# A diffusion-transformer block on one core: an attention head's sum turned by four float32 transposes in place of eight rounded products, its division moved to GpSimd

## The chip, the cores and the metric

The kernel runs on one core of one Trainium2 chip. The metric is the device time of one execution in microseconds (us); the time given for a kernel is the median over runs. A trace of one profiled execution shows every instruction of the five engines: TensorE (PE; its weight loads are listed apart as PEld), VectorE (DVE), ScalarE (ACT), GpSimd (POOL) and SyncE (SP), which issues DMAs.

## What is computed

One conditioned transformer block on x of shape (8, 512, 576) float32, with 16 heads of 36 features. The reference, cut to what matters:

```python
mods = (silu(c) @ ada_w + ada_b)[:, None, :]
m0, m1, m2, m3, m4, m5 = split(mods, 6)
y = layer_norm(x) * (1 + m1) + m0
q, k, v = split(y @ qkv_w + qkv_b, 3)                  # 16 heads of 36
attn = softmax(einsum('bhqd,bhkd->bhqk', q, k) / sqrt(36))
out = einsum('bhqk,bhkd->bhqd', attn, v)
x = x + m2 * (out.reshape(b, t, d) @ out_w + out_b)
y = layer_norm(x) * (1 + m4) + m3
x = x + m5 * (gelu(y @ w1 + b1) @ w2 + b2)
```

## The kernel before, in words

Everything is float32. A matrix product is made of products of float32r operands (a rounded float32 that TensorE multiplies in one pass): each operand is split into a rounded high part (`_hi`) and a rest (`_lo`), and hi x hi, hi x lo and lo x hi are added in PSUM. So most operands need a rounded copy, mostly on ScalarE, and a subtraction, mostly on VectorE.

The program has two parts. Part A is attention: a prologue, a loop over seven batches (`body(b, True)`), and the last batch written out apart (`body(B - 1, False)`). Part B is the MLP for all eight batches. Every engine has its own list of instructions in an order written out by hand, tied together by semaphores; nothing is scheduled automatically.

A batch of part A has 32 **units**, two for each head: an even unit takes the first 256 keys, an odd one the last 256. On TensorE a unit is: two products of scores for 256 keys and 512 queries into `sct` (L1381), then pieces of other work, then the product of the unit before with the values (`product`, L1332: four products into `pv`). ScalarE makes `e_f` = exp of `sct` (L787) and its rounded copy `e_hi` (L798). VectorE makes `e_lo` = e_f - e_hi (L1045): all 1024 columns in an even unit, the first 512 in an odd one; the other 512 of an odd unit are GpSimd's (L637).

The other work in a unit belongs to later batches and heads. In each group of four heads (8 units) the row maxima of the next group's scores are found: 16 score tiles `scs` (L1246, two or three in each of the first six units of a group, in two PSUM buffers) and VectorE's `rowmax` (L907), and four products that turn the maxima (L1255). The next batch's rows are normalised by VectorE in units 6 and 7 (L879, after GpSimd's `rstd`, L597 and L599) and transposed by TensorE from unit 8 on (L1238). Its projections run from unit 12 on: `project` (L1199; VectorE then makes the low part in `dense`, L893) and `project_v` (L1228; L899). GpSimd prepares the residual: `c_sb` for head 10 (L650) and one add to `xt` for each of heads 10 to 13 (L655).

The sum of a head is what the change touches. `v_sb` holds for each key and head the 36 high parts, the 36 low parts and a one (VW = 73 columns), so `pv` gets 73 rows for 512 queries: high sum, low sum and the softmax's denominator. For head h:
- `head_out` (ScalarE, unit 2h + 2): copies `pv` to SBUF twice, as float32 (`pv_f`, L751) and rounded (`pv_hi`, L752).
- GpSimd subtracts: `pv_lo` = pv_f - pv_hi (L645), after its e_lo of head h.
- `merge_head` (TensorE, unit 2h + 4): eight products (L1343), two for each 128 queries, with `pv_hi` and `pv_lo` as weights and a 73x38 matrix `merge` of zeros and ones on the moving side. It adds the two halves and turns the block, back into the same PSUM bank.
- `norm` (VectorE, unit 2h + 4): the reciprocal of the denominators (`rden`, L990), a wait for it, and the product into `attn` (L992). The product of head h + 2 waits for it (`o_done`), as it uses the same bank.

After unit 31 TensorE does the last projections, the merges of heads 14 and 15, and then, when VectorE has also copied the last 64 columns of `attn` (L1080), the transposes of `attn` (L1434) and the output projection (L1450).

Of the kernel before, what the change touches and what calls it, by code (L numbers as in the profile page):

```python
# [25 lines left out]
H, HD = 16, 36  # L26
# [12 lines left out]
VW = 2 * HD + 1  # L39
MW = HD + 2  # L40
# [117 lines left out]
def conditioned_block(nc, x, cond_t, wqk, bqk, wv, bv, wo, bo, w1, b1, w2, b2, ada_w, ada_b, out):  # L158
# [21 lines left out]
    merge_f = lay.tile("merge_f", [VW, MW])  # L180
    merge = lay.tile("merge", [VW, MW], F32R)
# [24 lines left out]
    pv_hi = lay.tile("pv_hi", [VW, 2, T], F32R)  # L206
    pv_at = lay.at
    pv_lo = lay.tile("pv_lo", [VW, 2, T], F32R)
    stacks_at = lay.at
    lay.at = pv_at  # L210
    pv_f = lay.tile("pv_f", [VW, 2, T])
    qs, ks = [], []
# [126 lines left out]
    pvhi_done = sem("pvhi_done")  # L339
    pvlo_done = sem("pvlo_done")  # L340
# [40 lines left out]
    def _(sp):  # L381
# [102 lines left out]
        sp.wait_ge(s_const, 11)  # L484
# [4 lines left out]
        sp.wait_ge(s_const, 12)  # L489
# [103 lines left out]
    def _(pool):  # L593
# [16 lines left out]
        pool.wait_ge(s_const, 7)  # L610

        pool.affine_select(out=merge_f[:, 0:HD], in_=merge_f[:, 0:HD], compare_op=ALU.not_equal, fill=1.0,
                           base=0, pattern=[[-1, HD]], channel_multiplier=1).then_inc(s_const, 1)
        pool.wait_ge(s_const, 8)
        pool.affine_select(out=merge_f[:, :], in_=merge_f[:, :], compare_op=ALU.not_equal, fill=1.0,
                           base=-HD, pattern=[[-1, MW]], channel_multiplier=1).then_inc(s_const, 1)
# [71 lines left out]
    def _(act):  # L688
# [57 lines left out]
        def head_out(b, h):  # L746
# [4 lines left out]
            act.activation(pv_f[:, h % 2, :], pv[h % 2][0:VW, :], ACT.Copy)  # L751
            act.activation(pv_hi[:, h % 2, :], pv[h % 2][0:VW, :], ACT.Copy).then_inc(pvhi_done, 1)  # L752
# [111 lines left out]
    def _(dve):  # L864
# [113 lines left out]
        dve.wait_ge(s_const, 13)  # L978
# [48 lines left out]
        def body(b, has_next):  # L1027
# [51 lines left out]
            dve.wait_ge(o_done, b * (H + 1) + H)  # L1079
# [483 lines left out]
```

## Time and profile before

| what | value |
|---|---|
| device time, median of 3 runs | 2403.59 us (2400.38 to 2409.96) |
| profiled execution: its span, first to last instruction | 2390.3 us |
| median of the runs less that span | 13.3 us |
| busy: TensorE, VectorE, ScalarE, GpSimd | 2213.0, 1213.3, 1091.9, 556.7 us |
| mean granted clock of TensorE | 0.960 of 2.4 GHz |
| chain that ended last | TensorE 65%, issue 17%, VectorE 7%, GpSimd 5%, ScalarE 3% |

The profiled execution's own time is not listed apart; its span and the 13.3 us that the median has around such a span stand for it. Part A fills the first 1430 us or so, part B the rest. A busy TensorE includes overlapping products, so its busy share is high even where it waits a little; the start times of its instructions say more. "Idle before" is the time for which an engine stood still before an instruction, with what released it. The chain is followed back from the last instruction, at each step to what released it.

### The profile page before, as it was taken

To read this page: it belongs to the slowest core of one execution; us is meant where nothing else is said; L and a number is where in the kernel's file an instruction comes from. 1 tells how busy PE (TensorE), PEld (TensorE's weight loads), DVE (VectorE), ACT (ScalarE), POOL (GpSimd) and SP (SyncE) were. 2 spreads that over 40 slices of the span, in tenths; PEclk is the share of its full clock that TensorE was granted. 3 is DMA by queue.
4 is the path that set the end of the run, shared out by engine and by line. 5 is a ranking of instruction groups with operands and counts; after the bars stand their busy time and mean duration, and the time that the engine had idled before them with its cause. 6 is when DMAs were issued, how large, how long until landed. Compare 5 with 4: busy or idle time off the path is not lost.

```text
span 2390.3 us, 35570 instructions
## 1 busy us (share of the span) xinstructions
PE 2213.0 (93%) x12220; PEld 1837.7 (77%) x12220; DVE 1213.3 (51%) x2004; ACT 1091.9 (46%) x1467; POOL 556.7 (23%) x416
## 2 busy tenths in 40 slices
PE   5879989989899899898998889999999999999998
PEld 2457867767777678677776568898989898989897
DVE  3477588586675875876767752322222222221211
ACT  2167476476574774764756743322232323232321
POOL 0033334234333343343333420110101010101010
PEclk8999999999999999999999669999999999999999
DMA  8423323333242323223324311110101010101010
GB/s 263 130 77 121 105 91 104 98 102 105 80 125 82 104 95 122 93 84 109 102 91 141 93 62 60 50 61 11 59 10 59 10 59 10 59 10 59 11 39 20
DMA packets 117975, 189.33 MB, mean 79 GB/s; under 512 B 33402, under 2 KB 33402, under 8 KB 117164
## 3 DMA queue, kind: packets, MB, share of 16 engines
q1 hardware_dynamic: 117812, 187.30, 24.3%
q8 instruction: 85, 1.39, 0.2%
q14 instruction: 78, 0.64, 0.1%
HBM read 129.99 MB, written 56.74 MB: 78 GB/s over the span
## 4 chain that ended last, share of the span: by engine, by line
PE 65%; issue 17%; DVE 7%; POOL 5%; ACT 3%; SPq 1%; DMA 1%; POOLq 0%; DVEq 0%; ACTq 0%
PE mm L1199 25%; PE pv L1499 9%; PE pv L1332 6%; PE scs L1502 5%; PE sct L1502 5%; PE scs L1246 3%; PE sct L1381 3%; PE pv L1343 2%; PE mm L1228 2%; POOL e_lo L637 2%; DVE xt L879 1%; DVE rowmax L907 1%; POOL pv_lo L645 1%; PE mm L1450 1%; POOL xt L661 1%
## 5 line engine op out<-in xcount | busy, mean ns | idle before, releaser
L1123 DVE TENSOR_TENSOR h_lo<-g_f,h_hi 128x512 fp32r<-128x512 f32 x144 | 106.0, 736 | 680.8 <-ACT h_hi L847 680.8
L844 ACT ACTIVATE g_f<-mm,b_sb 128x512 f32<-128x512 f32 x144 | 99.2, 689 | 674.2 <-PE mm L1199 674.1
L907 DVE TENSOR_REDUCE rowmax<-scs 128x1 f32<-128x512 f32 x512 | 340.1, 684 | 101.6 <-PE scs L1246 100.6
L1045 DVE TENSOR_TENSOR e_lo<-e_f,e_hi 128x1024 fp32r<-128x1024 f32 (+1 forms) x256 | 321.9, 1257 | 80.1 <-ACT e_hi L798 80.1
L787 ACT ACTIVATE e_f<-sct 128x1024 f32<-128x1024 f32 x256 | 261.4, 1021 | 149.9 <-PE sct L1381 149.2
L645 POOL TENSOR_TENSOR pv_lo<-pv_f,pv_hi 73x512 fp32r<-73x512 f32 x128 | 170.5, 1332 | 552.7 <-ACT pv_hi L752 552.7
L1199 PE MATMUL mm<-z_hi,w_hi 128*128 128x512 f32 x720 | 283.0, 393 | 7.1 <-DVE z_lo L1024 6.5
L1199 PE MATMUL mm<-z_lo,w_hi 128*128 128x512 f32 x720 | 281.9, 391 | 0.0
L1499 PE MATMUL pv<-w_piece,h_hi 128*128 128x256 f32 x1024 | 280.6, 281 | 0.4 <-DVE h_lo L1123 0.4
L798 ACT ACTIVATE e_hi<-e_f 128x1024 fp32r<-128x1024 f32 x256 | 270.8, 1058 | 7.1
L1246 PE MATMUL scs<-ks,qs 108*128 108x512 f32 x512 | 211.8, 441 | 55.2 <-DVE rowmax L907 55.2
L1199 PE MATMUL mm<-z_hi,w_lo 128*128 128x512 f32 x576 | 224.2, 389 | 0.0
L637 POOL TENSOR_TENSOR e_lo<-e_f,e_hi 128x512 fp32r<-128x512 f32 x128 | 185.0, 1445 | 133.4 <-ACT e_hi L798 133.4
L1499 PEld LDWEIGHTS pv<-w_piece,h_hi 128*128 128x128 f32 x1024 | 195.5, 191 | 7.8 <-issue 2.1
L1381 PE MATMUL sct<-qs,ks 110*128 110x512 f32 x512 | 174.3, 423 | 25.3 <-issue 10.0
L1332 PE MATMUL pv<-e_lo,v_sb 128*73 128x512 f32 x512 | 174.2, 421 | 15.5 <-DVE e_lo L1045 15.0
L1332 PE MATMUL pv<-e_hi,v_sb 128*73 128x512 f32 x512 | 172.2, 419 | 1.2 <-DVE attn L992 1.0
L1246 PEld LDWEIGHTS scs<-ks,qs 108*128 108x128 f32 x512 | 100.8, 199 | 92.1 <-DVE rowmax L907 76.9
L597 POOL TENSOR_TENSOR rstd<-moments,eps_half 128x4 f32<-128x4 f32 x16 | 3.3, 203 | 710.2 <-DVE moments L873 710.2
L1199 PEld LDWEIGHTS mm<-z_hi,w_hi 128*128 128x128 f32 x720 | 135.7, 188 | 34.6 <-DVE z_lo L1024 9.5
L1381 PEld LDWEIGHTS sct<-qs,ks 110*128 110x128 f32 x512 | 102.1, 203 | 66.9 <-issue 33.8
L1199 PEld LDWEIGHTS mm<-z_lo,w_hi 128*128 128x128 f32 x720 | 135.2, 188 | 22.9
(152 smaller groups left out, 4839.9 us busy)
## 6 DMA issues: line engine op xcount, KB each, us to landing
qk_scr<-dense SPq DMA_DIRECT2D x72, 512.0 KB, 2.8
qs<-qk_scr SPq DMA_DIRECT2D x192, 144.0 KB
ks<-qk_scr SPq DMA_DIRECT2D x192, 144.0 KB
xt<-in_x SPq DMA_DIRECT2D x64, 288.0 KB, 3.8
x<-xt SPq DMA_DIRECT2D x32, 288.0 KB, 2.2
raw_b<-in_w SPq DMA_DIRECT2D x8, 1152.0 KB, 5.3
xn<-x SPq DMA_DIRECT2D x32, 288.0 KB, 5.8
xr<-x SPq DMA_DIRECT2D x32, 288.0 KB, 5.5
```

The lines of the kernel that those rows point to most:

```text
L637: pool.tensor_tensor(e_lo[:, 1, T:], e_f[:, 1, T:], f32(e_hi[:, 1, T:]), ALU.subtract).then_inc(elo_pool, 1)
L645: pool.tensor_tensor(pv_lo[:, h % 2, :], pv_f[:, h % 2, :], f32(pv_hi[:, h % 2, :]), ALU.subtract).then_inc(pvlo_done, 1)
L787: act.activation(e_f[:, unit % 2, :].rearrange("p (k t) -> p k t", k=2), sct[:, :, :], ACT.Exp, scale=SCALE).then_inc(sct_free, 1)
L798: act.activation(e_hi[:, unit % 2, :], e_f[:, unit % 2, :], ACT.Copy).then_inc(ehi_done, 1)
L907: dve.tensor_reduce(rowmax[:, t, q * HQ + i:q * HQ + i + 1], scs[:, tile % 2, :], AX_X, ALU.max).then_inc(scs_free, 1)
L1045: dve.tensor_tensor(e_lo[:, unit % 2, cols], e_f[:, unit % 2, cols], f32(e_hi[:, unit % 2, cols]), ALU.subtract).then_inc(elo_done, 1)
L1199: last = pe.matmul(acc, w(k), y(k), start=(k == 0 and n == 0), stop=(k == NK - 1 and n == 1))
L1246: pe.matmul(scs[:, tile % 2, :], qs[q % 2][0:3 * HD, i, t * P:(t + 1) * P], ks[q % 2][0:3 * HD, i, :], start=True, stop=True).then_inc(scs ...
L1332: last = pe.matmul(pv[h % 2][0:VW, :], v_sb[:, 2 * pair + kk, h, :], e[:, unit % 2, kk * T:(kk + 1) * T], start=(pair == 0 and kk == 0 and ...
L1381: last = pe.matmul(sct[:, kk, :], ks[par][:, h % HQ, kt * P:(kt + 1) * P], qs[par][:, h % HQ, :], start=True, stop=True)
L1499: pe.matmul(pair, lhs[:, j % 2, toks], w2_part(j, rhs)[:, 0:YA], start=(j == 0 and n == 0 and t % 2 == 0), stop=(j == NJ - 1 and n == 2), ...
L1502: last = pe.matmul(y_own[t][:, 0:YB], lhs[:, j % 2, toks], w2_part(j, rhs)[:, YA:D], start=(j == 0 and n == 0), stop=(j == NJ - 1 and n == 2))
```

## The change

ScalarE copies the head's sum once, as float32. TensorE turns it with four plain transposes (the data as weights, a unit matrix of 74 columns on the moving side), so high and low sums and the denominator stand side by side for each query, 80 columns apart for the four groups of 128 queries. VectorE takes the reciprocal and adds the two halves by a reduction over pairs that reads 2 x 36 columns, into `o_sum` (four buffers in turn), with no wait between the two. GpSimd multiplies `o_sum` by the reciprocal into `attn`, three heads later, after its e_lo; for heads 14 and 15 a second, small product fills the copied last columns, which VectorE copied before. The values get a second column of ones (VW = 74). The matrix `merge` and the buffers `pv_hi` and `pv_lo` are gone.

```diff
-VW = 2 * HD + 1
-MW = HD + 2
+VW = 2 * HD + 2
+MW = 80
...
+        def normalise_head(b, h):
+
+            pool.wait_ge(rden_done, b * H + h + 1)
+            pool.wait_ge(o_done, b * H + h + 1)
+            pool.tensor_tensor(attn[:, :, h * HD:(h + 1) * HD], o_sum[:, h % 4, :, :],
+                               rden[:, h % 4, :, :].to_broadcast([P, NT, HD]), ALU.mult).then_inc(attn_done, 1)
+            if (h + 1) * HD > 4 * P:
+                skip = max(0, 4 * P - h * HD)
+                at = D + h * HD + skip - 4 * P
+                pool.tensor_tensor(attn[:, :, at:at + HD - skip], o_sum[:, h % 4, :, skip:HD],
+                                   rden[:, h % 4, :, :].to_broadcast([P, NT, HD - skip]), ALU.mult
+                                   ).then_inc(attn_done, 1)
...
-                pool.wait_ge(pvhi_done, b * H + h + 1)
-                pool.tensor_tensor(pv_lo[:, h % 2, :], pv_f[:, h % 2, :], f32(pv_hi[:, h % 2, :]), ALU.subtract
-                                   ).then_inc(pvlo_done, 1)
+                if h >= 3:
+                    normalise_head(b, h - 3)
...
+            for h in range(H - 3, H):
+                normalise_head(b, h)
...
-            act.activation(pv_f[:, h % 2, :], pv[h % 2][0:VW, :], ACT.Copy)
-            act.activation(pv_hi[:, h % 2, :], pv[h % 2][0:VW, :], ACT.Copy).then_inc(pvhi_done, 1)
+            act.activation(pv_f[:, h % 2, :], pv[h % 2][0:VW, :], ACT.Copy).then_inc(pvf_done, 1)
...
-            src = pv[h % 2][:, 0:NT * 64].rearrange("p (t c) -> p t c", c=64)
-            dve.reciprocal(rden[:, h % 4, :, :], src[:, :, HD:HD + 1]).then_inc(rden_done, 1)
-            dve.wait_ge(rden_done, b * H + h + 1)
-            dve.tensor_tensor(attn[:, :, h * HD:(h + 1) * HD], src[:, :, 0:HD],
-                              rden[:, h % 4, :, :].to_broadcast([P, NT, HD]), ALU.mult).then_inc(o_done, 1)
+            if h >= 4:
+                dve.wait_ge(attn_done, b * (H + 2) + h - 3)
+            src = pv[h % 2][:, 0:NT * MW].rearrange("p (t c) -> p t c", c=MW)
+            dve.reciprocal(rden[:, h % 4, :, :], src[:, :, 2 * HD:2 * HD + 1]).then_inc(rden_done, 1)
+            dve.tensor_reduce(o_sum[:, h % 4, :, :], src[:, :, 0:2 * HD].rearrange("p t (s d) -> p t d s", s=2),
+                              AX_X, ALU.add).then_inc(o_done, 1)
...
             norm(b, H - 1)
-            dve.wait_ge(o_done, b * (H + 1) + H)
-            dve.tensor_copy(attn[:, :, D:DP], attn[:, :, 4 * P:D]).then_inc(o_done, 1)
...
-            pe.wait_ge(pvlo_done, b * H + h + 1)
+            pe.wait_ge(pvf_done, b * H + h + 1)
             for t in range(NT):
-                for n, part in enumerate((pv_hi, pv_lo)):
-                    last = pe.matmul(pv[h % 2][:, 64 * t:64 * t + MW], part[:, h % 2, t * P:(t + 1) * P],
-                                     merge[:, :], start=(n == 0), stop=(n == 1))
+                last = pe.transpose(pv[h % 2][:, MW * t:MW * t + VW], pv_f[:, h % 2, t * P:(t + 1) * P],
+                                    ident[0:VW, 0:VW])
             last.then_inc(o_full, 1)
...
-            pe.wait_ge(o_done, b * (H + 1) + H + 1)
+            pe.wait_ge(attn_done, b * (H + 2) + H + 2)
```

Left out of the diff are the setting up of `merge`, counts of semaphores that follow from it, and the places of buffers in SBUF.

GpSimd's list for heads 10 to 12 of a batch in the loop, before (`pv_lo` is a head's subtraction, `c_sb` and `xt` the residual, the name behind "waits" the semaphore that an instruction waits for):

```order
L637 TENSOR_TENSOR e_lo<-e_f,e_hi 128x512 [waits ehi_done]
L644 REGISTER_ALU
L645 TENSOR_TENSOR pv_lo<-pv_f,pv_hi 73x512 [waits pvhi_done]
L649 REGISTER_ALU
L650 TENSOR_TENSOR c_sb<-c_sb,m_sb 128x576 [waits m2_in]
L651 ISA
L652 ISA [waits c2_done]
L655 TENSOR_TENSOR xt<-xt,c_sb 128x576 [waits xr_in]
L636 REGISTER_ALU
L637 TENSOR_TENSOR e_lo<-e_f,e_hi 128x512 [waits ehi_done]
L644 REGISTER_ALU
L645 TENSOR_TENSOR pv_lo<-pv_f,pv_hi 73x512 [waits pvhi_done]
```

The same place in the changed kernel:

```order
L638 TENSOR_TENSOR e_lo<-e_f,e_hi 128x512 [waits ehi_done]
L623 REGISTER_ALU
L625 TENSOR_TENSOR attn<-o_sum,rden 128x4x36 [waits o_done,rden_done]
L649 REGISTER_ALU
L650 TENSOR_TENSOR c_sb<-c_sb,m_sb 128x576 [waits m2_in]
L651 ISA
L652 ISA [waits c2_done]
L655 TENSOR_TENSOR xt<-xt,c_sb 128x576 [waits xr_in]
L637 REGISTER_ALU
L638 TENSOR_TENSOR e_lo<-e_f,e_hi 128x512 [waits ehi_done]
L623 REGISTER_ALU
L625 TENSOR_TENSOR attn<-o_sum,rden 128x4x36 [waits o_done,rden_done]
```

Before, what stands behind a head's e_lo (the subtraction, c_sb, xt) was held until ScalarE had copied that head's sum, one unit later; now the division that stands there belongs to a head three back, so e_lo, division, c_sb and xt follow each other without such a wait.

GpSimd's list around the reciprocal deviation of the next batch (`rstd`, heads 2 and 3), before:

```order
L597 TENSOR_TENSOR rstd<-moments,eps_half 128x4 [waits var_done]
L598 ISA
L599 TENSOR_TENSOR rstd<-rstd,eps_half 128x4 [waits rstd_done]
L644 REGISTER_ALU
L645 TENSOR_TENSOR pv_lo<-pv_f,pv_hi 73x512 [waits pvhi_done]
L636 REGISTER_ALU
L637 TENSOR_TENSOR e_lo<-e_f,e_hi 128x512 [waits ehi_done]
```

and in the changed kernel:

```order
L592 TENSOR_TENSOR rstd<-moments,eps_half 128x4 [waits var_done]
L593 ISA
L594 TENSOR_TENSOR rstd<-rstd,eps_half 128x4 [waits rstd_done]
L637 REGISTER_ALU
L638 TENSOR_TENSOR e_lo<-e_f,e_hi 128x512 [waits ehi_done]
L623 ISA
L625 TENSOR_TENSOR attn<-o_sum,rden 128x4x36 [waits o_done,rden_done]
```

The subtraction between `rstd` and the e_lo of head 3 is gone, and head 0's division, the first of the batch, stands behind that e_lo.

## Rows read from the trace of the kernel before

**Rows 1.** Busy time by stretch: us and instructions of each engine, granted clock, DMA.

```profile
616.10:666.40 50.30, 41.51 (x197) 31.00 (x198) 42.71 (x74) 37.66 (x48) 18.31 (x14) 0.90 0.28 84
666.40:714.80 48.40, 48.40 (x259) 38.30 (x258) 36.25 (x56) 35.44 (x46) 16.45 (x13) 1.00 0.44 136
714.80:745.00 30.20, 28.74 (x148) 22.01 (x147) 26.40 (x37) 19.68 (x26) 15.31 (x12) 1.00 0.24 82
745.00:777.30 32.30, 29.86 (x207) 27.81 (x205) 11.42 (x26) 9.02 (x18) 9.59 (x7) 1.00 0.26 90
1355.10:1416.50 61.40, 47.13 (x151) 33.07 (x152) 43.15 (x56) 36.55 (x44) 24.69 (x16) 0.50 0.31 97
```

The columns behind the stretch and its length are PE, PEld, DVE, ACT and POOL.

**Rows 2.** Timeline of TensorE: start us, us, instruction (x: merged), idle before.

```profile
657.81 0.40 PE L1246 MATMUL scs<-ks,qs 108*128 108x512 f32 x1
658.04 0.18 PE L1343 MATMUL pv<-merge,pv_hi 73*128 73x38 f32 x1
...
658.86 0.48 PE L1246 MATMUL scs<-ks,qs 108*128 108x512 f32 x1
659.17 0.60 PE L1238 MATMUL mm<-ident,xt 128*128 128x128 f32 x4
...
800.11 1.04 PE L1255 MATMUL mm<-nident,rowmax 128*4 128x128 f32 x8
```

**Rows 3.** Groups of weight loads: count | busy us, mean ns of one | idle before.

```profile
L1343 PEld LDWEIGHTS pv<-merge,pv_lo 73*128 73x128 f32 x512 | 104.7, 204 | 4.2
...
L1358 PEld LDWEIGHTS mm<-ident,xn 128*128 128x128 f32 x160 | 20.1, 150 | 7.9 <-ACT g_f L844 4.1 <-ACT g_f L763 3.0
L1255 PEld LDWEIGHTS mm<-nident,rowmax 128*4 128x4 f32 x256 | 19.6, 86 | 17.2 <-issue 11.2 <-DVE rowmax L907 1.7
```

**Rows 4.** Groups of the other engines' instructions.

```profile
L907 DVE TENSOR_REDUCE rowmax<-scs 128x1 f32<-128x512 f32 x512 | 340.1, 684 | 101.6 <-PE scs L1246 100.6
...
L645 POOL TENSOR_TENSOR pv_lo<-pv_f,pv_hi 73x512 fp32r<-73x512 f32 x128 | 170.5, 1332 | 552.7 <-ACT pv_hi L752 552.7
...
L752 ACT ACTIVATE pv_hi<-pv 73x512 fp32r<-73x512 f32 x128 | 74.8, 584 | 0.0
...
L650 POOL TENSOR_TENSOR c_sb<-c_sb,m_sb 128x576 f32<-128x576 f32 x8 | 11.4, 1421 | 0.0
...
L992 DVE TENSOR_TENSOR attn<-pv,rden 128x144 f32<-128x144 f32 x128 | 39.4, 308 | 4.4
...
L597 POOL TENSOR_TENSOR rstd<-moments,eps_half 128x4 f32<-128x4 f32 x16 | 3.3, 203 | 710.2 <-DVE moments L873 710.2
```

**Rows 5.** Timeline of ScalarE, GpSimd and VectorE in odd units, 21 and 25.

```profile
703.29 1.02 ACT L787 ACTIVATE e_f<-sct 128x1024 f32<-128x1024 f32 x1
...
705.48 1.29 POOL L637 TENSOR_TENSOR e_lo<-e_f,e_hi 128x512 fp32r<-128x512 f32 x1 [0.71 <-ACT e_hi L798]
705.85 1.46 DVE L1045 TENSOR_TENSOR e_lo<-e_f,e_hi 128x512 fp32r<-128x512 f32 x1
...
721.53 1.44 POOL L655 TENSOR_TENSOR xt<-xt,c_sb 128x576 f32<-128x576 f32 x1
...
722.42 2.33 DVE L1045 TENSOR_TENSOR e_lo<-e_f,e_hi 128x512 fp32r<-128x512 f32 x1
...
722.92 1.28 POOL L637 TENSOR_TENSOR e_lo<-e_f,e_hi 128x512 fp32r<-128x512 f32 x1
```

**Rows 6.** Timeline of VectorE where its e_lo starts ahead of GpSimd's, unit 31.

```profile
747.95 0.69 DVE L1045 TENSOR_TENSOR e_lo<-e_f,e_hi 128x512 fp32r<-128x512 f32 x1 [3.33 <-ACT e_hi L798]
```

**Rows 7.** Timeline around the next batch's normalisation, units 7 and 8 of the next batch.

```profile
806.01 2.76 DVE L879 TENSOR_SCALAR xt<-xt,moments,rstd 128x576 f32<-128x576 f32 x1 [0.92 <-POOL rstd L599]
...
807.18 1.27 POOL L637 TENSOR_TENSOR e_lo<-e_f,e_hi 128x512 fp32r<-128x512 f32 x1
...
811.89 1.97 PE L1238 MATMUL mm<-ident,xt 128*128 128x128 f32 x8 [3.15 <-DVE xt L882]
```

**Rows 8.** Timeline of TensorE at the end of a batch.

```profile
756.68 0.66 PE L1434 MATMUL scs<-ident,attn 128*128 128x128 f32 x4 [0.94 <-DVE attn L1080]
```

More of the change, by code:

```diff
@@ L179, in conditioned_block @@
     nident = lay.tile("nident", [P, P])
-    merge_f = lay.tile("merge_f", [VW, MW])
-    merge = lay.tile("merge", [VW, MW], F32R)
     bqk_sb = lay.tile("bqk_sb", [P, NC])
@@ L205, in conditioned_block @@
     m2_sb = lay.tile("m2_sb", [P, D])
[L206 to L210, printed above, removed]
     pv_f = lay.tile("pv_f", [VW, 2, T])
+    o_sum = lay.tile("o_sum", [P, 4, NT, HD])
+    stacks_at = lay.at = max(lay.at, v_at + NJ // 4 * 4 * 2 * D * 4)
     qs, ks = [], []
@@ L338, in conditioned_block @@
     pv_done = sem("pv_done")
-    pvhi_done = sem("pvhi_done")
-    pvlo_done = sem("pvlo_done")
+    pvf_done = sem("pvf_done")
+    attn_done = sem("attn_done")
     o_full = sem("o_full")
@@ L482, in _ @@
         sp.wait_ge(s_bo_out, 16)
-        sp.wait_ge(s_const, 11)
+        sp.wait_ge(s_const, 7)
         load_stack(0, 0, 0)
@@ L488, in _ @@
             write_chunk(0, c)
-        sp.wait_ge(s_const, 12)
+        sp.wait_ge(s_const, 8)
         load_stack(0, 1, 0)
@@ L599, in inverse_deviation @@
             pool.tensor_tensor(rstd[:, :], rstd[:, :], eps_half[:, 1, :], ALU.pow).then_inc(done, 1)
-        for n, (m, v) in enumerate(((ident[:, :], 0.0), (nident[:, :], 0.0), (merge_f[:, :], 0.0),
+        for n, (m, v) in enumerate(((ident[:, :], 0.0), (nident[:, :], 0.0),
                                     (eps_half[:, 0, :], EPS), (eps_half[:, 1, :], -0.5))):
@@ L606, in _ @@
         for n, (m, fill) in enumerate(((ident, 1.0), (nident, -1.0))):
-            pool.wait_ge(s_const, 5 + n)
+            pool.wait_ge(s_const, 4 + n)
             pool.affine_select(out=m[:, :], in_=m[:, :], compare_op=ALU.not_equal, fill=fill,
                                base=0, pattern=[[-1, P]], channel_multiplier=1).then_inc(s_const, 1)
[L610 to L616, printed above, removed]
         inverse_deviation(1, var_done, rstd_done)
@@ L623, in _ @@
         for i in range(2):
-            pool.wait_ge(s_const, 10 + i)
+            pool.wait_ge(s_const, 6 + i)
             pool.memset(f32(ks[i][96:3 * HD + 2, :, :]), 1.0).then_inc(s_const, 1)
-        pool.wait_ge(s_const, 12)
+        pool.wait_ge(s_const, 8)
         for i in range(2):
             pool.wait_ge(s_mod_out[i], 48)
-        pool.memset(f32(v_sb[:, :, :, VW - 1:VW]), 1.0).then_inc(s_const, 1)
+        pool.memset(f32(v_sb[:, :, :, 2 * HD:VW]), 1.0).then_inc(s_const, 1)
         pool.sem_inc(r_add, 1)
+        def normalise_head(b, h):
[9 more added lines that the diff above has]
+                                   ).then_inc(attn_done, 1)
         def body(b, has_next):
@@ L733, in _ @@
         weights_high(3)
-        act.wait_ge(s_const, 9)
-        act.activation(merge[:, :], merge_f[:, :], ACT.Copy).then_inc(s_const, 1)
         for c in range(3, NC - 2):
             chunk_hi(0, c, pro)
-        act.wait_ge(s_const, 13)
+        act.wait_ge(s_const, 9)
         for half, t in V_FIRST:
@@ L977, in _ @@
             chunk_low(0, c, pro)
-        dve.wait_ge(s_const, 13)
+        dve.wait_ge(s_const, 9)
         for i, (half, t) in enumerate(V_FIRST):
@@ L1275, in _ @@
         pro = Uses(0, PROLOGUE)
-        pe.wait_ge(s_const, 7)
+        pe.wait_ge(s_const, 6)
         pe.wait_ge(xhat_done, NT)
@@ L1313, in _ @@
         pe.wait_ge(s_w_lo, 8)
-        pe.wait_ge(s_const, 13)
+        pe.wait_ge(s_const, 9)
         pe.wait_ge(v_done, NT + 2)
@@ L1324, in product @@
             if pair == 0 and h >= 2:
-                pe.wait_ge(o_done, b * (H + 1) + h - 1)
+                pe.wait_ge(o_done, b * H + h - 1)
             for part, e in enumerate((e_hi, e_lo)):
```

## Prediction

> **What bounds the kernel now.** I read the stretches of one batch first, then TensorE's order of time in a busy stretch, then the groups of instructions, and last the places where two engines meet. In the table of stretches [rows 1] the first four rows are one batch of the loop, 161.2 us: units 0 to 11, units 12 to 23, units 24 to 30, and the end with the output projection. In units 12 to 23 TensorE is busy for all 48.40 of 48.40 us, while VectorE is busy for 36.25 and ScalarE for 35.44: TensorE sets the pace, and what leaves its queue there leaves the time. In units 24 to 30 TensorE is busy 28.74 of 30.20 and VectorE 26.40: the two are close. In units 0 to 11 TensorE stands still for 8.8 us and VectorE is busy for 42.71 of 50.30: VectorE sets the pace there. The last batch (the fifth row) runs at the low granted clock (0.50, that is 1.2 GHz) for some 61 us. The MLP after it has no head in it and stays as it is.
>
> **The merge on TensorE.** The eight products of a head start 0.11 us apart, from 658.04 on; the score after them starts at 658.86, and the next instruction at 659.17, 0.31 later, where the score ahead of the merge, at 657.81, is followed after 0.23 [rows 2]. So a merge costs 0.82 + 0.08, about 0.89 us = 8 x 0.11. Their moving side has only 38 columns, so what takes 0.11 us is loading 128 columns of weights. The change puts four transposes of a 74x128 block there: 128 weight columns, 74 moving ones. Two rows bound one: four 128x128 transposes of float32 stand (0.60 - 0.27)/3 = 0.11 us apart [rows 2], so it costs at most 0.11; and eight float32 products with 128 moving and only 4 weight columns stand (1.04 - 0.27)/7 = 0.11 apart [rows 2], so the float32 moving side alone costs 0.11 per 128 columns, and 74 columns at least 0.064. Which end holds depends on the weights. A load's time has 86 ns in it at 4 columns, 204 at 128 rounded ones and 150 at 128 columns of a transpose [rows 3]: above the base, the transpose's load takes (150 - 86)/(204 - 86) = 54% of the rounded one's, about 0.06 us. So I take 0.067, near the low end: 4 x 0.067 = 0.27 us. A merge then saves 0.62 us; the bounds are 0.89 - 0.44 = 0.45 and 0.89 - 0.26 = 0.63.
>
> The Trainium skill says otherwise: "TensorE: Matmul & The Clock Gate", Part 4, has a PE-mode transpose at about 275 ns inside a kernel. By that four would cost 1.10 us, and a merge would lose 0.21 us where I have it gain 0.62. The trace has them 0.11 us apart; only a single one's duration, 0.27, is that long.
>
> **ScalarE and GpSimd.** ScalarE loses the rounded copy, 584 ns a head [rows 4]. In even units it stands before the exponential of the next unit, which starts with no idle time before it (at 703.29 [rows 5]), so that exponential and its rounded copy come about 0.5 us earlier. GpSimd loses the subtraction of 1332 ns and gets the division, 128x144. Between its 128x4 at 203 ns and its 128x576 at 1421 ns [rows 4] 144 elements lie at 0.51 us, which I take; the ends are 0.20 and 1.33. The division stands right behind the subtraction of e_lo, three heads later than its data, so it never waits; but it lengthens GpSimd's run. That matters, because VectorE and GpSimd block each other: VectorE's e_lo of 512 columns takes 0.69 us when it is first [rows 6], 1.46 when GpSimd's e_lo began before it, and 2.33 when an add to xt and the e_lo stand back to back there [rows 5]. In an odd unit GpSimd will now run e_lo and division, 1.29 + 0.51, but from 0.5 us earlier on: VectorE's e_lo ends where it ends now. I cost this at nothing; the cover is ScalarE's 0.5 us, and without it each head costs VectorE up to 0.51.
>
> **VectorE.** The product with the reciprocal (144 elements, 308 ns) becomes a sum over pairs, 288 elements read. From 308 at 144 and 684 for a reduction of 512 [rows 4] I take 0.455, +0.15 us a head (ends 0.31 and 0.68). In units 12 to 23, where it is idle for 12.1 us, that is hidden.
>
> **The sum for a batch of the loop (us).**
> - Merges in units 12, 14, 16, 18, 20, 30 and the two at the end, on TensorE's path: 8 x 0.62 = -5.0.
> - Unit 22: its merge saves 0.62, but the order of GpSimd puts the product for c_sb (1421 ns [rows 4]) behind e_lo and division of head 10, where it now stands behind the next unit's work. VectorE's e_lo of unit 21 waits for it, and TensorE needs the bank that VectorE empties next: +0.8. Together +0.2.
> - Units 24 to 28: for heads 12 and 13 GpSimd runs e_lo, division and xt in one go, 1.28 + 0.51 + 1.44 = 3.23 us, where the e_lo used to come last; VectorE's e_lo ends about 0.75 later twice, and 0.7 earlier in unit 29. VectorE sets the pace here, so the three merges save nothing: +0.5.
> - Units 0 to 11: the first normalised tile of the next batch takes 2.76 us because GpSimd's subtraction and e_lo block it, while TensorE waits 3.15 us [rows 7]. Division in place of subtraction: -0.75. Unit 5's e_lo: -0.5. Four heads' sums at 0.15: +0.6; one subtraction of y_lo behind a division: +0.4. Together -0.25.
> - The end: TensorE waits 0.94 us for the last head [rows 8]. On VectorE the chain is the product, 0.31 [rows 4], and a copy, which I set at the same 0.3; it becomes 0.455 there, then on GpSimd 0.51 and a tail of 36 columns at 0.27 (same line), and a hand-over of 0.1: +0.8.
>
> Sum -3.75, times 7 = -26. The last batch: at 1.2 GHz a merge costs twice, 1.7, and four transposes 0.53; 6 of its 16 merges at -1.2, half of them behind other waits since TensorE is busy 47 of 61 us [rows 1]: about -4, and -2 for ScalarE. **Total -32 us.** The profiled execution's span is 2390.3 us with some 13 us around it in the median of 2403.6, so I set the sum against the median: 2371.6, say **2371 us**. The bounds of the transposes alone make the batch -2.2 to -3.8; with the other terms it may be off by 2 us either way, so the forecast's own range is 2355 (-5.75 x 7 - 8) to 2391 (-1.75 x 7).
>
> **Rivals.**
> - *More of it on the path.* Where VectorE sets the pace it is often held by ScalarE and GpSimd, which both lose work (0.58 and 0.8 us a head). If 12 of 16 merges count: -12 x 0.62 - 0.75 + 0.8 = -7.4 a batch, x 7 = -52, last batch -9: 2343 us. For it: VectorE has 12 us free in units 12 to 23. Against: 42.71 of 50.30 busy in units 0 to 11.
> - *Nothing left.* Transposes at 0.11 (8 x 0.45 = 3.6), unit 22 and the stretch after it at +2.0, the first stretch at +0.6, the end at +1.0: zero a batch, last batch -3: 2400 us. For it: the only row of a float32 transpose shows 0.11.
> - *Slower: the shared path of GpSimd and VectorE.* If the exponential does not come earlier, each of some ten heads in units 12 to 30 costs VectorE 0.51 + 0.15, and c_sb and xt add 4.3: 10.9 us a batch. VectorE is free for 12.1 + 3.8 = 15.9 us there. Unit 30 and the end still save 3 x 0.62 = 1.9, and -0.25 and +0.8 stay: it decides once less than 10.9 - 1.35 = 9.6 us of that idle time can be used, since the score tiles tie TensorE to VectorE within two tiles. With 5 usable the batch loses 5.9 - 1.35 = 4.5: x 7 = +32, less 2: 2434 us.
> - *Slower: a transpose at its full 0.27 us*, nothing overlapping: 1.08 in place of 0.89, +0.2 on eight merges, +1.7 + 1.0 + 0.5 - 0.25 + 0.8 = +3.75 a batch: 2430 us. This is the skill's figure above; the spacing in rows 2 speaks against it.
>
> That TensorE's queue has four instructions in place of eight shows in the order; that the change does not do what it says is out.
>
> **How the numbers follow.** Forecast 0.60, more on the path 0.17, nothing left 0.13, the blocked VectorE 0.07, the slow transpose 0.03. About 0.5%, 12 us, can be told from no change, so under 2391.6 is faster: 0.60 + 0.17, less 0.02 at the forecast's edge = 0.75; same 0.13 + 0.02 = 0.15; slower 0.10. The range leaves the two slow cases out and takes in the others, 2343 with its own spread of some 18 down to 2325, and 2400 up to 2402.
>
> **What would show it.** Right: four transposes under 0.07 us apart and a merge near 0.27; the pv_f copy followed at once by the exponential; GpSimd's division near 0.5 us; VectorE's sum near 0.46; VectorE's e_lo of 512 columns still near 1.3 us in the mean; units 12 to 20 shorter by 0.6 for each even one; the first normalised tile near 2.0 us. Wrong: a mean e_lo of 1.8 us or more with TensorE waiting for VectorE in units 12 to 23, transposes 0.11 apart, or a sum that takes far over 0.68.

## The result and the profile after

The changed kernel takes **2307.39 us** (median of 4 runs, 2306.07 to 2314.34) against 2405.82 us for the kernel before on the same chip: a ratio of 0.9615, 95% interval 0.9592 to 0.9637. It is faster by 3.85%, three times what was forecast (-32 us) and beyond the low end of the range (2325).

The two traced spans differ by less, 2390.3 to 2306.2, 84.1 us. The runs listed with the changed kernel show spans 1.8 us under their times, so the 13.3 us that were taken to lie around the span of before are not there: the traced execution of before was some 12 us quicker than the median of 2403.59. Of the 84.1, the seven batches of the loop give 73.0 (10.4 each, by the starts of their first score products), the last batch up to its unit 31 gives 13.3, the rest of that batch with the MLP 1.1, and the prologue takes 3.2 more.

The same stretches of a batch of the changed kernel as in [rows 1], and units 24 to 31 of its last batch (stretch, length, then busy us and instructions of PE, PEld, DVE, ACT, POOL, granted clock, DMA):

```profile
586.43:635.21 48.78, 38.45 (x182) 27.06 (x181) 41.66 (x75) 35.58 (x43) 12.03 (x11) 0.93 0.28 86
635.21:680.16 44.95, 44.61 (x233) 34.35 (x232) 35.44 (x56) 32.62 (x40) 14.89 (x15) 1.00 0.46 145
680.16:706.68 26.52, 25.74 (x132) 19.51 (x130) 22.17 (x37) 18.19 (x21) 12.41 (x11) 1.00 0.31 95
706.68:737.74 31.06, 28.94 (x202) 27.02 (x200) 10.77 (x25) 8.21 (x16) 8.45 (x10) 1.00 0.28 91
1277.10:1331.80 54.70, 39.13 (x129) 24.49 (x128) 38.50 (x55) 35.19 (x40) 24.26 (x20) 0.59 0.36 108
```

In this batch units 12 to 23 became shorter by 3.45 us, as the merges there should make them; but units 24 to 30 became shorter by 3.68 us where the forecast had next to nothing (TensorE stands still for 0.8 us of them now, for 1.5 before). The low clock, 61 us without a break in the last batch before, now comes in pieces (mean 0.59).

TensorE's order of time around a merge, and the groups of the changed kernel (count | busy us, mean ns | idle before); the e_lo row is VectorE's share of an odd unit:

```profile
673.26 0.60 PE L1253 MATMUL mm<-nident,rowmax 128*4 128x128 f32 x4
673.79 0.47 PE L1340 MATMUL pv<-ident,pv_f 74*128 74x74 f32 x4
674.07 0.38 PE L1226 MATMUL mm<-wv_hi,y_hi 128*128 128x288 f32 x1
```

```profile
L1045 DVE TENSOR_TENSOR e_lo<-e_f,e_hi 128x512 fp32r<-128x512 f32 x128 | 124.2, 970 | 57.5 <-ACT e_hi L797 57.4
...
L625 POOL TENSOR_TENSOR attn<-o_sum,rden 128x144 f32<-128x144 f32 x128 | 85.4, 670 | 44.4 <-DVE o_sum L992 44.4
...
L1340 PE MATMUL pv<-ident,pv_f 74*128 74x74 f32 x512 | 58.9, 240 | 0.0
L992 DVE TENSOR_REDUCE o_sum<-pv 128x144 f32<-128x288 f32 x128 | 54.3, 425 | 0.0
...
L1340 PEld LDWEIGHTS pv<-ident,pv_f 74*128 74x128 f32 x512 | 53.2, 148 | 20.5 <-issue 8.9
```

and the e_lo row of the kernel before:

```profile
L1045 DVE TENSOR_TENSOR e_lo<-e_f,e_hi 128x512 fp32r<-128x512 f32 x128 | 162.0, 1265 | 80.1 <-ACT e_hi L798 80.1
```

A merge is 0.28 us from its first transpose to the next product here (673.79 to 674.07); where scores follow it, 0.22, against 0.81 for the eight products of before. VectorE's e_lo of 512 columns went from 1265 to 970 ns; the forecast had it unchanged.

The changed kernel's timeline in units 21, 22 and 25 and around the next batch's normalisation (start us, us, then the instruction), to set beside [rows 5, 7]:

```profile
671.27 1.29 POOL L638 TENSOR_TENSOR e_lo<-e_f,e_hi 128x512 fp32r<-128x512 f32 x1 [5.59 <-ACT e_hi L797]
...
672.14 0.96 DVE L1045 TENSOR_TENSOR e_lo<-e_f,e_hi 128x512 fp32r<-128x512 f32 x1
672.52 0.88 POOL L625 TENSOR_TENSOR attn<-o_sum,rden 128x144 f32<-128x144 f32 x1
...
674.94 1.43 POOL L655 TENSOR_TENSOR xt<-xt,c_sb 128x576 f32<-128x576 f32 x1 [0.17 <-POOL c_sb L650]
...
675.55 1.90 DVE L1045 TENSOR_TENSOR e_lo<-e_f,e_hi 128x1024 fp32r<-128x1024 f32 x1
...
682.00 1.44 POOL L655 TENSOR_TENSOR xt<-xt,c_sb 128x576 f32<-128x576 f32 x1
...
686.63 1.29 POOL L638 TENSOR_TENSOR e_lo<-e_f,e_hi 128x512 fp32r<-128x512 f32 x1 [3.19 <-ACT e_hi L797]
...
687.25 1.22 DVE L1045 TENSOR_TENSOR e_lo<-e_f,e_hi 128x512 fp32r<-128x512 f32 x1
687.88 0.88 POOL L625 TENSOR_TENSOR attn<-o_sum,rden 128x144 f32<-128x144 f32 x1
```

```profile
613.19 1.02 POOL L594 TENSOR_TENSOR rstd<-rstd,eps_half 128x4 f32<-128x4 f32 x1
...
614.90 0.56 DVE L878 TENSOR_SCALAR xt<-xt,moments,rstd 128x576 f32<-128x576 f32 x1
...
615.93 1.39 POOL L638 TENSOR_TENSOR e_lo<-e_f,e_hi 128x512 fp32r<-128x512 f32 x1 [1.72 <-ACT e_hi L797]
616.22 1.15 DVE L881 COPY xt<-xt 128x64 f32<-128x64 f32 x1
...
619.81 1.96 PE L1236 MATMUL mm<-ident,xt 128*128 128x128 f32 x8 [1.77 <-DVE xt L881]
```

Unit 21 starts at 668.32 here and at 702.04 in the trace of before. GpSimd's e_lo so begins 2.95 us into the unit where it began 3.44 in, and VectorE's, which waits for it, ends 4.78 in where it ended 5.27 in. And it is VectorE that goes on when GpSimd's e_lo is done: the division behind it is held up (0.88 us; 0.43 where nothing is in its way). In unit 25 no add to xt stands ahead of the e_lo: it ran at 682.00, a unit earlier, and VectorE needs 1.22 us where it needed 2.33. The first normalised tile takes 0.56 us in place of 2.76.

The last head of a batch, before (first fence) and after: VectorE's last `v_sb` ahead of it, its reciprocal, and the chain to the transposes of `attn`:

```profile
755.30 0.46 DVE L899 TENSOR_TENSOR v_sb<-mm,v_sb 128x288 fp32r<-128x288 f32 x1 [1.88 <-ACT v_sb L699]
755.77 0.18 DVE L990 RECIPROCAL rden<-pv 128x4 f32<-128x4 f32 x1
755.99 0.31 DVE L992 TENSOR_TENSOR attn<-pv,rden 128x144 f32<-128x144 f32 x1
```

```profile
716.87 0.46 DVE L898 TENSOR_TENSOR v_sb<-mm,v_sb 128x288 fp32r<-128x288 f32 x1 [1.56 <-ACT v_sb L701]
717.24 0.17 DVE L991 RECIPROCAL rden<-pv 128x4 f32<-128x4 f32 x1
717.33 0.43 DVE L992 TENSOR_REDUCE o_sum<-pv 128x144 f32<-128x288 f32 x1
...
717.90 0.42 POOL L625 TENSOR_TENSOR attn<-o_sum,rden 128x144 f32<-128x144 f32 x1 [1.69 <-DVE o_sum L992]
718.29 0.43 POOL L630 TENSOR_TENSOR attn<-o_sum,rden 128x144 f32<-128x144 f32 x1
...
718.77 0.66 PE L1431 MATMUL scs<-ident,attn 128*128 128x128 f32 x4 [2.12 <-POOL attn L630]
```

and the first scores of the next batch, before and after:

```profile
777.35 0.73 PE L1381 MATMUL sct<-qs,ks 110*128 110x512 f32 x2 [1.55 <-issue]
```

```profile
737.74 0.63 PE L1378 MATMUL sct<-qs,ks 110*128 110x512 f32 x2
...
741.71 0.50 PE L1244 MATMUL scs<-ks,qs 108*128 108x512 f32 x1 [0.88 <-DVE rowmax L906]
```

### The profile page after: what moved, and what is told of

The parts are those of the page before. It is cut to its first block, busy times and chain, and to the rows that moved or that the text cites. A ratio compares the mean times of both kernels' runs of the same rounds, so it can differ in the third digit from the quotient of the medians.

```text
span 2306.2 us, 34637 instructions
## 1 busy us (share of the span) xinstructions
PE 2120.8 (92%) x11708; PEld 1745.8 (76%) x11708; DVE 1164.7 (51%) x1996; ACT 1032.4 (45%) x1338; POOL 463.3 (20%) x429
## 4 chain that ended last, share of the span: by engine, by line
PE 46%; DVE 4%; ACT 2%; issue 1%; DMA 0%; POOL 0%; DVEq 0%; SPq 0%; POOLq 0%; ACTq 0%
PE mm L1197 20%; PE pv L1496 9%; PE scs L1499 6%; PE sct L1499 6%; PE pv L1330 1%; PE mm L1447 1%; DVE rowmax L906 1%; DVE e_lo L1045 1%; PE scs L1244 1%; PE sct L1378 1%; PE mm L1226 1%; PE mm L1355 1%; ACT w_hi L771 0%; DVE xr L1135 0%; DVE c_sb L1132 0%
## 5 line engine op out<-in xcount | busy, mean ns | idle before, releaser
L1045 DVE TENSOR_TENSOR e_lo<-e_f,e_hi 128x1024 fp32r<-128x1024 f32 (+1 forms) x256 | 287.5, 1123 | 57.9 <-ACT e_hi L797 57.4
L1378 PE MATMUL sct<-qs,ks 110*128 110x512 f32 x512 | 168.7, 411 | 13.8 <-DMA qs<-negmax 8.1
L1330 PE MATMUL pv<-e_lo,v_sb 128*74 128x512 f32 x512 | 168.3, 411 | 14.1 <-DVE e_lo L1045 13.6
L1330 PE MATMUL pv<-e_hi,v_sb 128*74 128x512 f32 x512 | 168.6, 412 | 2.2 <-DVE o_sum L992 2.2
L1499 PE MATMUL scs<-w_piece,h_hi 128*128 128x320 f32 x512 | 148.1, 312 | 0.0
L1499 PE MATMUL sct<-w_piece,h_hi 128*128 128x320 f32 x512 | 148.0, 312 | 0.0
```

Of the source, the lines that this page charges most:

```text
L1045: dve.tensor_tensor(e_lo[:, unit % 2, cols], e_f[:, unit % 2, cols], f32(e_hi[:, unit % 2, cols]), ALU.subtract).then_inc(elo_done, 1)
L1330: last = pe.matmul(pv[h % 2][0:VW, :], v_sb[:, 2 * pair + kk, h, :], e[:, unit % 2, kk * T:(kk + 1) * T], start=(pair == 0 and kk == 0 and ...
L1378: last = pe.matmul(sct[:, kk, :], ks[par][:, h % HQ, kt * P:(kt + 1) * P], qs[par][:, h % HQ, :], start=True, stop=True)
L1499: last = pe.matmul(y_own[t][:, 0:YB], lhs[:, j % 2, toks], w2_part(j, rhs)[:, YA:D], start=(j == 0 and n == 0), stop=(j == NJ - 1 and n == 2))
```

## The experiments

All start from the changed kernel. Each time is a median of 4 or more runs, and is set against the 2307.39 us above. The changed kernel was not timed again beside them; the kernel before had medians of 2401.7, 2399.9, 2400.1 and 2398.7 us in the four sets and 2405.8 above, so differences under some 7 us are not told apart. Three things that the change took away were put back, alone and together.

**e1**, ScalarE's copy:

```diff
-            act.activation(pv_f[:, h % 2, :], pv[h % 2][0:VW, :], ACT.Copy).then_inc(pvf_done, 1)
+            act.activation(pv_f[:, h % 2, :], pv[h % 2][0:VW, :], ACT.Copy)
+            act.activation(pv_x[:, :], pv[h % 2][0:VW, :], ACT.Copy).then_inc(pvf_done, 1)
```

> The changed kernel (2307 us) with ScalarE's second, rounded copy of a head's sum put back (written to a buffer that nothing reads, ahead of the signal to TensorE). Theory L (the lead of ScalarE): without that copy the exponential of an odd unit, and so GpSimd's e_lo, starts 0.5 us earlier than before, and VectorE's e_lo of that unit ends that much earlier; with the copy back VectorE's e_lo of 512 columns has a mean of 1.2 us or more again (0.97 in the changed kernel, 1.27 before), and 2.5 us a batch or more come back: 2325 to 2340. Theory G (GpSimd's order: the subtraction that held back the residual adds is gone): under 5 us, 2307 to 2312. Theory P (TensorE alone: 16 merges of 0.62 us are 9.9 us a batch, which is what a batch lost): no change, 2305 to 2310.

2330.71 us (2325.77 to 2334.15), +23. The time is what L expected, the mean e_lo less than that (1123 ns). Part of the loss lies where it wasn't looked for, in units 12 to 22: there a late ScalarE makes GpSimd's e_lo come second, and TensorE waits for it, in this run's timeline in unit 16:

```profile
660.84 1.80 POOL L639 TENSOR_TENSOR e_lo<-e_f,e_hi 128x512 fp32r<-128x512 f32 x1 [6.30 <-ACT e_hi L799]
...
662.69 0.14 PEld L1332 LDWEIGHTS pv<-e_lo,v_sb 128*74 128x74 f32 x1 [0.47 <-POOL e_lo L639]
```

**e2**, GpSimd's subtraction behind its wait (`sub_done` only orders the buffer with itself):

```diff
+                pool.wait_ge(pvf_done, b * H + h + 1)
+                pool.wait_ge(sub_done, b * H + h + 1)
+                pool.tensor_tensor(pv_x[:, :], f32(pv_x[:, :]), f32(pv_x[:, :]), ALU.subtract).then_inc(sub_done, 1)
                 if h >= 3:
                     normalise_head(b, h - 3)
```

> The changed kernel with a subtraction of 74x512 put back on GpSimd behind its e_lo and behind the wait for ScalarE's copy of the head, as before (on a buffer of its own, in place, read by nothing else), ahead of the division and the residual adds. Theory G: the adds to xt run just ahead of GpSimd's e_lo again, VectorE's e_lo of units 25, 27 and 29 takes some 2 us, and units 24 to 28 give back most of the 3.6 us a batch: 2330 to 2345 with what units 7 and 8 lose. Theory L: the subtraction still starts 0.5 us earlier than before, so only part: 2310 to 2325. Theory P: no change, 2305 to 2310.

2358.04 us (2355.07 to 2362.45), +51: more than any theory had. The pair of xt and e_lo is back, in unit 27 of this run:

```profile
720.81 1.43 POOL L661 TENSOR_TENSOR xt<-xt,c_sb 128x576 f32<-128x576 f32 x1
...
721.93 2.10 DVE L1051 TENSOR_TENSOR e_lo<-e_f,e_hi 128x512 fp32r<-128x512 f32 x1
722.20 1.28 POOL L641 TENSOR_TENSOR e_lo<-e_f,e_hi 128x512 fp32r<-128x512 f32 x1
```

**e3**, both (GpSimd subtracts ScalarE's second copy, as before):

> Both put back: ScalarE's second copy, and GpSimd's subtraction of it behind the wait; the division stays on GpSimd too, and TensorE keeps its four transposes. Theory L or G: 5 to 8 us a batch come back, since VectorE and GpSimd are then as late as before or later: 2345 to 2370. Theory P: 2305 to 2312. If both e1 and e2 are near 2307 and this one is not, the two covered each other.

2375.78 us (2374.0 to 2377.85), +68, a little over the top. Only TensorE's part of the change, the sum and the moved division are left here, and they give 26 us against before in the same set: close to the -32 us of the forecast.

**e4**, TensorE's time:

```diff
-            for t in range(NT):
+            for t in [n % NT for n in range(3 * NT)]:
```

> The changed kernel with every transpose of a head issued three times (twelve at 0.064 us in place of four, 0.51 us more a merge, close to the 0.89 us of the eight products); ScalarE, VectorE and GpSimd have the work of the changed kernel. Theory P: all 16 merges count, 16 x 0.51 = 8.2 us a batch, 60 to 68 us in all: 2365 to 2375. Theories L and G: only the merges where TensorE sets the pace count (units 12 to 30 and the end, 8 to 11 of them, 4 to 5.6 us a batch): 2335 to 2350.

2356.19 us (2354.12 to 2363.45), +49, between the two. A merge is now 0.74 us up to the scores behind it. Units 12 to 30 lose 4.3 us a batch (units 24 and 26 0.6 and 0.5 each, unit 28 nothing) and units 0 to 11 nothing, as L and G have it; the end loses 2.8, of which its two merges are 1.0 at most, and most of the rest is a pause of TensorE ahead of the next batch, taken up below.

**e5**, all three:

> All three put back into the changed kernel: ScalarE's second copy, GpSimd's subtraction behind the wait, and each transpose issued three times; what is left of the change is VectorE's sum in place of its product and the division on GpSimd. If the time of before is made of these three, it comes back: 2390 to 2410 (before: 2402 here). If the division and the sum gained or cost something of their own, it lies beyond that: under 2385, or over 2415.

2405.87 us (2401.45 to 2408.65), 0.2% above the kernel before (ratio 1.0019, 1.0005 to 1.0034). So the three are the whole gain: with them back, the sum on VectorE and the division on GpSimd give nothing of their own.

**e9 and e10** complete the table: ScalarE's copy with TensorE's time, and GpSimd's subtraction with TensorE's time.

> ScalarE's second copy and the tripled transposes put back, GpSimd's subtraction left out: what of before is changed is GpSimd's part. So far: the copy alone 2331, the transposes alone 2356, the subtraction alone 2358, copy and subtraction 2376, all three 2406. If the costs add, 2331 + 2356 - 2307 = 2380. If they cover each other (whichever engine is last sets the pace), the dearer of the two nearly alone: 2356 to 2365, and GpSimd's part is then worth 40 us or more by itself. If two of the three are needed for any gain, near 2400.

> GpSimd's subtraction and the tripled transposes put back, ScalarE's second copy left out: what of before is changed is ScalarE's part. If the costs add, 2358 + 2356 - 2307 = 2407, that is nothing gained by ScalarE's part alone. If they cover each other, 2360 to 2375: ScalarE's part is then worth 30 us or more by itself.

e9: 2374.95 us (2371.84 to 2377.65), near the sum of the two costs. e10: 2388.22 us (2384.29 to 2393.61), between its cases. The table (change against the changed kernel; the stretches in us a batch, worked out from the starts of the units' score products in each trace, mean of seven batches):

| put back | us | units 0-11 | 12-23 | 24-30 | end | last batch, to unit 31 |
|---|---|---|---|---|---|---|
| ScalarE (e1) | +23 | 0.8 | 1.5 | 0.9 | -0.2 | 1.5 |
| GpSimd (e2) | +51 | 3.1 | 0.5 | 3.0 | 0.2 | 5.9 |
| TensorE (e4) | +49 | 0.0 | 2.7 | 1.6 | 2.8 | 1.8 |
| ScalarE, GpSimd (e3) | +68 | 1.0 | 1.4 | 5.6 | 0.5 | 8.3 |
| ScalarE, TensorE (e9) | +68 | 1.0 | 3.2 | 2.1 | 2.7 | 8.1 |
| GpSimd, TensorE (e10) | +81 | 1.6 | 3.1 | 2.9 | 2.8 | 7.4 |
| all (e5) | +98 | 1.7 | 2.9 | 5.1 | 2.6 | 11.0 |
| kernel before | +98 | 1.8 | 3.4 | 4.3 | 1.0 | 13.3 |

Read from the bottom, each part alone brings less than read from the top: TensorE 30 (e5 to e3), GpSimd 31 (e5 to e9), ScalarE 18 (e5 to e10), 79 together, and all three 98. Differences under 1 us in the column "end" can come from the clock alone: in four of seven batches of the changed kernel the granted clock falls to 1.2 GHz there for 3.4 us, and the end is 1.5 us longer; in e13 it does so in none.

**What of GpSimd's part it is.** e7 is e2 without its first line, the wait; e13 has that line alone; e14 has neither, but holds division, c_sb and the adds of heads 10 to 13:

```diff
+                if H // 2 + 2 <= h < H // 2 + 2 + NT:
+                    pool.wait_ge(sct_free, b * UN + 2 * h + 5)
                 if h >= 3:
                     normalise_head(b, h - 3)
```

> The changed kernel with the subtraction of 74x512 on GpSimd directly behind its e_lo, with no wait for ScalarE (own buffer, in place), ahead of the division. In the trace of before VectorE's e_lo, waiting, lost to a second GpSimd instruction of 512 or more columns that stood right behind the first (27 of 28 times: 2.1 to 2.3 us); in the trace after it went ahead of the division (69 of 78 times). Theory B (a division lets a waiting VectorE go first, a subtraction of 512 columns does not): VectorE's e_lo in units 13, 19 and 21 takes some 2.2 us, and the time is 2340 or more. Theory F (whoever waits first goes first, whatever stands behind): 0.97 us there, and under 2325.

> The changed kernel with GpSimd waiting for ScalarE's copy of the head behind its e_lo, as before, but with no subtraction. If the wait by itself is what cost, most of e2's 51 us: 2340 to 2358. If wait and subtraction cost only together (the wait ends some 0.7 us into the next odd unit; division 0.43 and add 1.44 are then done by 2.6, ahead of the e_lo at 2.9): 2305 to 2315, and units 24 to 29 unchanged.

> The changed kernel with division, c_sb and the adds to xt of heads 10 to 13 held until the exponential of the next odd unit is done (1.8 us into it), so that the add ends behind the release of GpSimd's e_lo and the two stand back to back as before; no work is added. If that pair is the loss in units 24 to 29, VectorE's e_lo of units 25, 27 and 29 takes 1.7 us or more, and 1 to 2.5 us a batch come back, all of it in units 24 to 30: 2314 to 2326. If not: 2305 to 2310.

e7: 2331.18 us (2325.53 to 2334.23), +24. VectorE's e_lo is short, as F has it, but the time is neither theory's: units 24 to 30 lose 0.0, units 0 to 12 lose 3.2 us a batch. e13: 2305.76 us (2303.62 to 2306.54), nothing. e14: 2333.09 us (2328.67 to 2334.67), +26, more than expected; units 24 to 30 lose 1.8 us a batch with no work added, units 0 to 23 lose 1.0, and the last batch 5.8. So in units 24 to 30 it is not the subtraction's time that costs, nor the wait: together they push the add to xt up against the e_lo. In units 0 to 12, where e2 loses 3.7 us a batch, e7 loses 3.2 and e13 0.4: there it is the subtraction's own time. Unit 25 of e7, where the subtraction stands behind the e_lo and VectorE passes it:

```profile
698.80 1.29 POOL L641 TENSOR_TENSOR e_lo<-e_f,e_hi 128x512 fp32r<-128x512 f32 x1 [2.20 <-ACT e_hi L802]
699.41 1.23 DVE L1050 TENSOR_TENSOR e_lo<-e_f,e_hi 128x512 fp32r<-128x512 f32 x1
700.05 1.49 POOL L649 TENSOR_TENSOR pv_x<-pv_x 74x512 fp32r<-74x512 f32 x1
```

**The division.** e6 moves it to VectorE, behind the sum (with a wait for the reciprocal and the sum); e8 moves `normalise_head(b, h - 3)` on GpSimd ahead of the wait for e_hi.

> The changed kernel with the division on VectorE, right behind the sum (o_sum times the reciprocal, some 0.3 us a head and a wait for the two results before), and none on GpSimd. Theory V (VectorE's time counts where it sets the pace, the division on GpSimd is free): some 8 heads a batch at 0.35 to 0.45 us, less 0.5 us at the end of a batch: +2 to +3 a batch, 2320 to 2330. Theory S (the division on GpSimd blocks VectorE as the slower rival of the prediction had it): 2285 to 2303.

> The changed kernel with GpSimd's division moved ahead of its e_lo of the same head, where GpSimd is idle and its data are there. If the division behind the e_lo still costs VectorE something (0.87 us in place of 0.43 when the two meet), some of it goes: 2297 to 2305, with a division of 0.43 us nearly everywhere. If VectorE goes first anyway and GpSimd has time, no change: 2303 to 2311.

e6: 2315.39 us (2311.94 to 2316.28), +8, V's sign and less than its size: 1.4 us a batch in units 0 to 11, given back in part at the end (0.3 where the clock does not fall there). GpSimd's division is thus worth some 8 us with the rest of the change in place, just beyond what can be told, and nothing in e5. e8: 2309.47 us (2308.49 to 2311.05), no change.

**A faster version** was looked for by giving GpSimd the second half of e_lo in more units: e11 in units 2, 4, 6, 8 and 10, e12 in 28 too, e15 in 2 and 4 alone.

```diff
-                cols = slice(0, T if unit % 2 else 2 * T)
+                cols = slice(0, T if unit in POOL_UNITS else 2 * T)
```

> The changed kernel with GpSimd taking the second 512 columns of e_lo in units 2, 4, 6, 8 and 10 too (VectorE 512 in place of 1024 there). In these units VectorE starts its e_lo 1 to 3 us after ScalarE's copy, so GpSimd can be done by then. Theory V (VectorE sets the pace in units 0 to 11): 0.6 us a unit, 2 to 3 us a batch: 2285 to 2296. Rival (the two engines hold each other up, so what VectorE does not do itself it waits for): 2302 to 2320.

> As the run before, with unit 28 too, where TensorE still waits 1.1 us in the changed kernel. Theory V: another 0.5 us a batch: 2281 to 2293. Rival: GpSimd's division and add to xt come between, and unit 29 loses what unit 28 gains: as the run before, or some us more.

> The changed kernel with GpSimd taking the second half of e_lo in units 2 and 4 alone; the run with 2, 4, 6, 8 and 10 lost in units 8, 10 and 12 (0.9, 0.6 and 0.6 us) and gained 0.5 us in units 3 and 5. Those gains without the losses: -0.5 us a batch, 2302 to 2306, within what can be told from no change.

2316.37 (2313.31 to 2317.26), 2317.37 (2311.83 to 2320.55) and 2307.29 us (2306.72 to 2308.03): for e11 and e12 the rival held, and e15 is no change. In e11 and e12 unit 3 gains 0.3 us and units 8, 10 and 12 lose 0.4 to 0.9. None beats the changed kernel.

## Why the prediction was wrong

- **The merge: right.** 0.27 us was forecast, 0.28 measured, transposes 0.064 us apart in the median; units 14, 16, 18, 20 and 30 are shorter by 0.56 to 0.64, unit 12 by 0.41. The spacing is the bound that the forecast had for 74 moving columns. That the float32 load is the shorter one (148 ns, 204 for the rounded one) fits, as worked out; no run changes it alone. The Trainium skill's figure ("TensorE: Matmul & The Clock Gate", Part 4, a transpose at about 275 ns) stood behind the slow-transpose rival: a single one shows 240 ns here, but four stand 0.064 apart, and the measurement decides.
- **The first step that failed:** "VectorE's e_lo ends where it ends now. I cost this at nothing". ScalarE's 0.5 us was seen, and then spent against a division that was to hold VectorE up. It did not: a waiting VectorE went ahead of the division 69 of 78 times (counted from the trace after, for its e_lo and y_lo begun beside a GpSimd instruction with the division within 0.15 us behind it), and the e_lo ended 0.49 us earlier. ScalarE's part is worth 18 to 23 us (e1, e5 to e10).
- **The second, and larger: units 24 to 28, forecast +0.5, measured -3.6 up to unit 29.** The forecast kept the adds to xt in the run with the e_lo and only changed their order. In fact they no longer wait for a subtraction and are over a unit before the e_lo. e14 shows that their place alone is worth 1.8 us a batch there; e2 against e7, 3.0. "The three merges save nothing" failed with it: e4 shows that those of units 24 and 26 count, now that VectorE is not held there. GpSimd's part of the change is worth 31 to 51 us (e2, e5 to e9).
- **Unit 22: forecast +0.2, measured -0.66.** It is not c_sb but the add to xt behind it that holds VectorE's e_lo, of unit 22 (1.90 us in place of 1.21), and that lies behind TensorE's work.
- **Units 0 to 11: forecast -0.25, measured -1.8.** The first tile was put at 2.0 us and takes 0.56, as no subtraction follows `rstd`; the 64-column copy behind the second tile takes 1.15 us instead (0.20 behind the others). Unit 8, where TensorE waits for these tiles, is shorter by 1.9. Unit 5, put at -0.5, is 0.9 longer, after gains of 0.6 in units 4 and 6 each. In -1.8 is a loss of 1.0 in unit 1, which belongs to the next point.
- **The end: forecast -1.24 + 0.8, measured -0.95, and +1.0 in unit 1: about nothing.** The step that failed is the last merge's saving. From VectorE's last sum or product to TensorE's transposes the chain grew by 0.75 us (0.69 before, 1.44 after), as costed, though head 15's second product is one of 128x144 (0.43 us) and not of 36 columns (0.27). But VectorE's reciprocal starts behind its `v_sb`, 1.2 us after TensorE's last projection product in both traces, so the shorter merge only makes TensorE wait longer: 2.12 us for the last head, 0.94 before [rows 8]. At six of the seven turns of before TensorE also pauses for 1.5 to 2.1 us ahead of the next batch's first scores, and the profile shows nothing that it waits for; in the changed kernel it does not. At the seventh, out of the loop, there is no pause, and the end takes 31.09 us; the changed kernel's takes 31.06 wherever its clock does not fall. What holds the start of a batch did not change: VectorE needs 3.02 us from its last product of the residual to its first maximum in both traces, and TensorE, once it came sooner, waits for that in unit 1.
- **Sizes:** VectorE's sum 425 ns (455 forecast), GpSimd's division 0.43 where nothing is in its way (0.51), 0.67 in the mean, as VectorE holds it up.
- **The last batch: forecast -6, measured -13.3.** The same units of a batch of the loop (0 to 30) became shorter by 9.5 us, so most of it is the same gain, under-sized here as there. The clock was taken as fixed, and was not: it is low for 58 us of that batch up to unit 31 before and for 32 after. What broke it up is not shown. e3 and e5 have it in pieces too (38 and 37 us) and keep 8.3 and 11.0 of the 13.3 us, so the clock is the smaller part.
- **The rivals.** "More of it on the path" named the right cause, that ScalarE and GpSimd hold VectorE, but priced it at 12 merges of TensorE time, when what came free was time of the other two engines. "Slower: the shared path" rested on the division blocking VectorE; in e6, without that division on GpSimd, the kernel is not faster.

The forecast was in effect that of e3: one engine's saving, with the other two costed at nothing.

## What to carry to other kernels

Where several engines take turns at the pace, cost each engine's removed work on its own, and ask what the instruction behind it is now free to do earlier: here a subtraction of 1.3 us mattered about as much through the add that it pushed up against another engine's work as through its own time. When an engine loses a wait, write down the times at which its next instructions are ready, and look there for collisions that go, not only for those that come. Parts put back alone and together (eight versions) show whether the parts' gains add; here 79 of 98 us do.

## What the runs showed of the hardware

- **Who goes first between GpSimd and VectorE.** Where a VectorE instruction had begun to wait beside a GpSimd instruction and a second one of GpSimd stood within 0.15 us behind it, in the kernel before GpSimd's second went first 27 of 28 times (an add or the subtraction, then an e_lo or an add); in the changed kernel VectorE went ahead of the division 69 of 78 times, and all nine others had begun within 0.03 us of the first one's end; in e7 it passed the subtraction behind the e_lo 81 of 83 times; in e14, xt and then e_lo, it was 8 to 7, the eight begun 0.24 us or more ahead of the add's end and the seven within 0.01 us of it. The Trainium skill ("SBUF — State Buffer", section "Who interferes with whom") says: "Issue order, not op shape, decides who blocks." For a single pair the traces agree (VectorE 0.69 us when first [rows 6], 0.96 when GpSimd's e_lo began 0.87 us earlier, in unit 21 above). For a run of two they do not always: in [rows 5] VectorE's e_lo begins at 722.42, GpSimd's second instruction at 722.92, and VectorE ends last. There VectorE had begun 0.55 us ahead of the add's end and lost, in e14 it had begun 0.24 us ahead and won, with the same two GpSimd instructions: neither their kind nor VectorE's lead settles it, and what does stays open.
- **A small GpSimd product** of 128x144 takes 0.43 us where nothing is in its way, 0.37 for 128x112; the 128x576 of c_sb, four times as large, takes 1.42.
- **The clock's low stretch** in the last batch went from 61 us in one piece to pieces of 3 to 14 us without any change in that batch but the one to its heads. e5, as slow as the kernel before, has it in pieces of 3 to 17 us, so the length of the batch does not settle it.
- **TensorE's pause at the turn of the loop.** In the kernel before (eight products a merge) and in e4, e5, e9 and e10 (twelve transposes) TensorE stands still for 1.4 to 2.1 us ahead of the first scores at each of the six turns within the loop. In the changed kernel and in the eleven others (four transposes) it does so at none. Why stays open.
